# Six plain weight blocks and ten windows of seven products, with weight scales from sums of magnitudes

**Profiler page.** How to read it: one execution, slowest core, us unless ns; L and a number is a source line. 1 busy time by engine, 2 the same in 40 slices (tenths; PEclk the granted TensorE clock), 3 DMA queues, 4 the chain that set the end, 5 groups by cost and what they waited for, 6 DMA issues and landing times.

```text
span 956.6 us, 12915 instructions
## 1 busy us (share of the span) xinstructions
PE 900.2 (94%) x4746; PEld 423.3 (44%) x4746; DVE 742.7 (78%) x1099; ACT 393.7 (41%) x403; POOL 178.0 (19%) x157
## 2 busy tenths in 40 slices
PE   0589999999999989999999999999999999999995
PEld 0234444444455446544444444444444444444442
DVE  7987665987898999879988986563987876978832
ACT  2556757897854544323233232112323323313311
POOL 0014233574234740000000000000011111111011
PEclk9989999999999989999999999999999999999998
DMA  7887988899889300054444443586237399824111
GB/s 292 318 312 269 322 293 274 327 324 299 272 267 387 137 1 1 19 184 173 186 167 187 143 154 132 207 318 224 96 108 246 107 296 299 266 100 170 40 66 55
DMA packets 73018, 192.19 MB, mean 201 GB/s; under 512 B 8192, under 2 KB 22528, under 8 KB 71936
## 3 DMA queue, kind: packets, MB, share of 16 engines
q1 hardware_dynamic: 68000, 175.15, 52.5%
q0 software_dynamic: 4960, 16.26, 4.9%
HBM read 132.66 MB, written 58.72 MB: 200 GB/s over the span
## 4 chain that ended last, share of the span: by engine, by line
PE 74%; DVE 17%; issue 3%; ACT 3%; DMA 1%; POOL 1%; DVEq 0%; POOLq 0%; ACTq 0%; SPq 0%
PE ps L1554 21%; PE ps L1797 10%; PE ps L1796 10%; PE ps L1795 10%; PE ps L1700 7%; PE ps L1701 7%; PE ps L1702 7%; DVE XY L1026 2%; DVE RX L1387 2%; DVE bnst L956 1%; DVE R L1226 1%; DVE wst L1219 1%; DVE RX L1390 1%; DVE RX L1037 1%; ACT R L795 1%
## 5 line engine op out<-in xcount | busy, mean ns | idle before, releaser
L1700 PE MATMUL ps<-XY,R 128*128 128x512 f16 x512 | 194.8, 381 | 2.9 <-DVE XY L1076 1.7
L1701 PE MATMUL ps<-XY,R 128*128 128x512 f16 x512 | 194.8, 380 | 0.0
L1702 PE MATMUL ps<-XY,R 128*128 128x512 f16 x512 | 194.8, 380 | 0.0
L1795 PE MATMUL ps<-XY,R 128*128 128x512 f16 x448 | 169.8, 379 | 0.0
L1796 PE MATMUL ps<-XY,R 128*128 128x512 f16 x448 | 169.8, 379 | 0.0
L1797 PE MATMUL ps<-XY,R 128*128 128x512 f16 x448 | 169.8, 379 | 0.0
L1554 PE MATMUL ps<-R,RQ 128*128 128x512 f16 x512 | 113.3, 383 | 3.5 <-DVE XY L1004 3.3
L904 ACT ACTIVATE acc<-acc,rsel,bnst 128x512 f32<-128x512 f32 x32 | 26.1, 814 | 160.7 <-DVE acc L1501 160.7
L1554 PEld LDWEIGHTS ps<-R,RQ 128*128 128x128 f16 x512 | 50.0, 99 | 66.7 <-issue 5.0
L1700 PEld LDWEIGHTS ps<-XY,R 128*128 128x128 f16 x512 | 50.4, 98 | 61.9 <-issue 2.7
L1702 PEld LDWEIGHTS ps<-XY,R 128*128 128x128 f16 x512 | 50.3, 98 | 60.9 <-issue 0.8
(11 more groups left out here) (190 smaller groups left out, 1327.3 us busy)
## 6 DMA issues: line engine op xcount, KB each, us to landing
RC<-in_ctx_t SPq DMA_DIRECT2D x64, 512.0 KB, 5.5
XY<-in_x SPq DMA_DIRECT2D x16, 1024.0 KB, 7.7
XY<-in_xT SPq DMA_DIRECT2D x32, 512.0 KB, 7.5
y_kept<-XY SPq DMA_DIRECT2D x32, 512.0 KB, 6.9
mixed_rows<-RX SPq DMA_DIRECT2D x16, 1024.0 KB, 4.1
RX<-in_w_t SPq DMA_DIRECT2D x32, 512.0 KB, 5.5
RQ<-y_kept SPq DMA_DIRECT2D x34, 256.0 KB, 2.7
halves_kept<-XY SPq DMA_DIRECT2D x4, 2048.0 KB, 15.4
```

The lines of the kernel that those rows point to most:

```text
L1700: pe.matmul(acc, w_hi[s][:, k, :], hi, start=(k == 0), stop=False)
L1701: pe.matmul(acc, w_hi[s][:, k, :], lo, start=False, stop=False)
L1702: return pe.matmul(acc, w_lo[s][:, k, :], hi, start=False, stop=(k == NK - 1))
L1795: pe.matmul(acc, p_hi[i][:, k, :], hi, start=(k == 0), stop=False)
```

**Timings so far.**

| | before |
|---|---|
| measured time, median of 3 | 956.22 us |
| the profiled execution's own time | 958.37 us |
| span of its trace | 956.6 us |
| TensorE matmul busy | 900.2 us, 94% |
| VectorE busy | 742.7 us, 78% |
| ScalarE busy | 393.7 us, 41% |
| GpSimd busy | 178.0 us, 19% |
| chain that ended last | TensorE 74%, VectorE 17%, issue 3%, ScalarE 3% |

**Computes.**

```python
def fake_quant(x, scale, zp):
    q = clip(round(x / scale + zp), 0, 255)
    return (q - zp) * scale

# x: 2 x 1024 x 2048, ctx: 2 x 2048 x 2048, weight: 2048 x 2048, centroids: 64 x 2048
x = x + matmul(fake_quant(layernorm(x)), fake_quant(ctx))
h = layernorm(x)
hits = softmax(h @ centroids.T / 0.1, axis=-1) > 0.01
query_sel, cluster_sel = any(hits, axis=1), any(hits, axis=0)
dense = h @ weight.T + bias
x = x + where(query_sel[:, None] & cluster_sel[assignments][None, :], dense, 0)
```

**Change tried.**

`OP` goes from 8 to 6, so `NW` from 8 to 10, and the units stand behind other tiles. The scale of a weight block is taken from a sum of magnitudes that ScalarE accumulates, in place of VectorE's maximum (for the first two blocks the maximum stays). The very last tile is put together in another order. TensorE takes its branch on the zero points once, ahead of the first transposes, in place of two branches further on.

```diff
-        OP = 8
+        OP = 6
...
-        UNIT_AT = {n: u for u, n in enumerate([3] + [GA * o + g for o in range(1, OP - 3) for g in range(GA - 1)]
-                                              + [GA * (OP - 3), N0, N0 + 1])}
+        UNIT_AT = {n: u for u, n in enumerate([3] + list(range(GA, GA + 3)) + list(range(2 * GA, N0 + 4)))}
...
# GpSimd
-                    pool.wait_ge(pmax_ready, w + 1)
-                    pool.partition_all_reduce(pair_w[w % 2][:, 1:2], pair_w[w % 2][:, 0:1], P,
+                    pool.wait_ge(pmax_ready, 2 * w + 2)
+                    pool.partition_all_reduce(pair_w[w % 2][:, 1:3], pair_w[w % 2][:, 6:8], P,
...
# ScalarE
+            def bound_w(o, s):
+                act.wait_ge(w_in[s], 16 * (o // 2 + 1))
+                wait(act, wmax_ready, o - 2)
+                act.activation(xu8[:, :], w_f[s], ACT.Abs, accum_out=wst[:, s, 0:1]).then_inc(wmax_ready, 1)
...
+            bound_w(2, 0)
             exp(1)
...
+            bound_w(3, 1)
             mask_tile(1, 0)
...
             for o in range(2, OP - 2):
                 for g in range(GA):
                     mask_and_unit(o, g)
+                    if g == 1:
+                        bound_w(o + 2, o % 2)
                 high_w(o + 2, o % 2)
+
+            def bound_pair(w):
...
+                for blk in range(4):
+                    act.wait_ge(raw_in[blk], 16 * (w + 1))
...
+                for h in range(2):
+                    wait(act, pmax_ready, 2 * w + h)
+                    act.activation(xu8[:, :], raw[:, h * D:(h + 1) * D], ACT.Abs,
+                                   accum_out=pair_w[w % 2][:, 6 + h:7 + h]).then_inc(pmax_ready, 1)
...
             for half in range(2):
+                if half == 1:
+                    bound_pair(0)
...
             for w in range(NW):
+                bound_pair(w + 1)
...
-                mask_sum(w, 3)
-                part_high(w + 1, 6)
+                if w < NW - 1:
+                    mask_sum(w, 3)
+                    part_high(w + 1, 6)
+                else:
+                    n = NTILES - 1
+                    o = PIECES[n][1]
+                    act.wait_ge(sum_ready, NP * w + 5)
+                    act.wait_ge(final_step, n - 1)
+                    act.activation(t_out[n % 2], s2_sb, ACT.Identity, scale=pair_osc[w % 2][:, o % 2:o % 2 + 1],
+                                   bias=rsel[:, 1, o:o + 1]).then_inc(masked_ready, 1)
# VectorE
-            max_w(2, 0)
...
-            max_w(3, 1)
...
             for o in range(2, OP - 2):
                 out_scale(o, o % 2)
-                max_w(o + 2, o % 2)
                 for g in range(GA):
                     finish_and_mix(o, g)
                 scale_w(o + 2, o % 2)
                 low_w(o + 2, o % 2)
-
-            def pair_max(w):
...
-                dve.tensor_reduce(pair_w[w % 2][:, 0:1], raw_w.rearrange("p s m -> p (s m)"), AX.X, ALU.max,
-                                  apply_absolute_value=True).then_inc(pmax_ready, 1)
...
-            pair_max(0)
...
-                pair_max(w + 1)
...
-                add_product(w, 6, 6, s2_sb, t[3], m + 3)
-                part_low(w + 1, 6)
-                finish(m + 3)
-                pair_out_scale(w + 1)
+                if w < NW - 1:
+                    add_product(w, 6, 6, s2_sb, t[3], m + 3)
...
+            n = NTILES - 1
...
+            dve.wait_ge(masked_ready, n + 1)
+            dve.tensor_tensor(t, t, q, ALU.mult).then_inc(last_step, 1)
...
+            dve.tensor_tensor(u, u, t, ALU.add).then_inc(last_step, 1)
+            dve.wait_ge(product_ready, products_of(NW - 1, 6))
+            dve.wait_ge(last_step, 2)
+            dve.scalar_tensor_tensor(out=t, in0=product_bank(NW - 1, 6), scalar=pair_osc[(NW - 1) % 2][:, o % 2:o % 2 + 1],
+                                     in1=q, op0=ALU.mult, op1=ALU.mult).then_inc(last_step, 1)
+            dve.wait_ge(last_step, 3)
+            dve.tensor_tensor(u, u, t, ALU.add).then_inc(final_step, 1)
# TensorE
-            pe.wait_ge(consts, 5)
-            for t in range(PEEL):
-                transposes(t, t % 2, t % 4)
-
             def batch0(frac):
 
+                pe.wait_ge(consts, 5)
+                for t in range(PEEL):
+                    transposes(t, t % 2, t % 4)
...
-            either(batch0)
-            either(batch1)
+            def both(frac):
+                batch0(frac)
+                batch1(frac)
+
+            either(both)
```

**Estimate beforehand.** TensorE sets the feed-forward time as long as VectorE feeds it, and VectorE falls behind: 956.2 - 10.3 - 1.6 + 2.9 + 19.5 and about 1 us for store waits give 967.7 us; range 962 to 975 us, slower 90%.

**Effect.** The edit cost 2.2% of the run time.

| | after the change |
|---|---|
| measured time, median of 4 | 978.17 us (972.92 to 981.08) |
| ratio to the kernel before | 1.0221, 95% interval 1.0197 to 1.0244 |
| the profiled execution's own time, and span | 972.92 us, 971.1 us |
| TensorE matmul busy | 889.3 us, 92% |
| VectorE / ScalarE / GpSimd busy | 729.4 / 451.8 / 185.5 us |

The change makes the kernel slower by 22 us. TensorE has 48 matmuls fewer (4,698 in place of 4,746), and yet it ends 15.2 us later in the traces (last matmul at 961.69 us, before at 946.49).

The account below looks back on a forecast made before the run.

Parts of the forecast that it names:

- should just fit: Plain tiles behind block 5's start: VectorE's later backlog, last unit's store and first pair's load fit into four tiles; no added time.
- Two windows for two blocks save 48 matmuls, 10.3 us: Feed-forward part on TensorE: two plain blocks (384 matmuls) become two windows of seven products (336), 10.3 us less.
- Block 5's weights come some 19.5 us late: Plain blocks: VectorE's units delay block 5's weights to about 534 us; TensorE wants them at 514, waiting some 19.5 us.
- Block 4's weights cost 2.9 us more than before: Ahead of block 4: VectorE loses two maximum searches, 2.2 us each, gains one unit; TensorE waits another 2.9 us.
- The shorter last tile saves some 1.6 us: End of the kernel: the 0.82 us mask and one 0.70 us pass go, some 1.6 us with gaps.
- The branch at the head is worth nothing that counts: Head of the kernel: TensorE's changed branch brings nothing that counts in the time.
- The strongest way to the other side: Plain blocks: VectorE gains on its backlog early enough for block 5; only savings remain, about 944.5 us; faster given 7%.
- About 1 us allowed for units that wait for their stores: Mixing units: about 1 us added to the sum because units wait for their stores.

**Why the prediction had the direction right and the size wrong.**

The main cause: sixteen mixing units, one every 8.8 us, have to be done before the first of the seven products can begin, and the cut from eight plain blocks to six takes away two of the blocks under which VectorE had time for them. VectorE ends the last unit at 565.7 us, and its store, the first pair's load, the sums and the mixing put the first product at 594.55 us. Fed without a break from 482.3 us, the eight last plain tiles of 48 x 0.216 = 10.4 us would have let TensorE begin it at 565. With eight plain blocks and all else of the change kept the kernel took 950.67 us, with six 978.17. With most of the additions at the end of each unit left out, the last unit ended 8.7 us sooner, the first product began 8.8 us sooner and the kernel was 11.1 us faster.

The step that failed is that VectorE's backlog, the last unit's store and the first pair's load "should just fit" into the plain tiles that are left, so that nothing is lost behind block 5 (blocks are counted from 0). The first two windows of seven products lost 4.4 us to waits in the first trace of the changed kernel; in a second one 4.6 us, and 2.6 more to slow matmuls behind them. The steps of the forecast, one by one:

- *Two windows for two blocks save 48 matmuls, 10.3 us.* Right: 4,698 matmuls in place of 4,746, at 0.216 us.
- *Block 5's weights come some 19.5 us late.* Right in size, 18.0 us, in part by luck: VectorE took 41.7 us from the low half of block 4 to that of block 5, 1.4 more than forecast, but TensorE, slowed by half clock, also came there 2.8 us later. And it is not a cost that can be taken out by itself. With those weights moved ahead of two units the wait went to 0.64 us, TensorE stood 21.8 us ahead of the first product, and the kernel took 977.11 us.
- *Block 4's weights cost 2.9 us more than before.* Mis-sized: 4.8 us more (5.76 against 0.98). From block 2 to block 4 VectorE lost 4.8 us on the trace before. Two searches for a maximum were counted as a gain of 2.2 us each; a search had taken 2.28, but in its place VectorE stood 0.85 us for the tile that ScalarE masks.
- *The rest just fits into the last four plain tiles.* This step failed. The first product's first low half was ready at 594.49 us, and TensorE, its last plain matmul begun at 594.11, came just then; but only because TensorE itself was late by then. And the second window's weights hung on a tile's store that took 14.94 us beside the load of the mixed rows: TensorE stood 3.6 us ahead of the second window, and in the first 0.8 us for that load itself.
- *The sum had no term for the clock.* After its two waits TensorE made 26 steps from matmul to matmul at 0.43 us in place of 0.216, 5.2 us; 6.9 us in the second trace. Little of that counts by itself ahead of the first product: 2.8 us fell before block 5's weights were there and only shortened that wait, and the first product's weights were not ready before 594.49 us. The 2.6 us behind the second window's wait in the second trace do count.
- *The shorter last tile saves some 1.6 us.* From the last matmul to the end the traces show 0.7 us less than before (9.4 against 10.1), and 1.7 less with eight plain blocks.
- *The branch at the head is worth nothing that counts.* Right for the time: alone it gave 955.94 us, ratio 0.9995 (0.998 to 1.0009), although TensorE's first attention matmuls start 3.7 us earlier with it.
- *The strongest way to the other side, block 5 ready in time and 944.5 us* (its own terms give 944.3). Wrong as a way: with block 5 ready in time the kernel stayed at 977.11 us, for the first product is bound behind it.

The forecast had +11.5 us, the medians give +21.9. The first trace is of the shortest run, 972.92 us; the second is of a run of 979.33, nearer to the median, and its terms give +20.4 of the +20.9 us between its span and that of the trace before: block 3 done 3.8 us earlier (no term in the forecast), the added waits for block 4 4.5 (2.9) and block 5 19.3 (19.5), slow matmuls 6.9 (none), the first two windows 4.6 (none), the matmuls saved -10.4 (-10.3), the end -0.7 (-1.6). About 1 us allowed for units that wait for their stores shows as no term of its own.

Along the time axis the forecast went wrong late. Its steps, block 5's weights at 534 us and six tiles of 10.4 us behind them, put the first product at about 596 us; it began at 594.55 and, in the second trace, at 598.18. So the early start, the wait for block 4 and the slow matmuls nearly cancel up to there, which the forecast did not foresee, and most of what it lacks lies in the first two windows and at the end. Why the second trace reached block 4 3.5 us later than the first stays open.

**What to carry to other kernels.**

When a stage that covers another engine's work is shortened, work out the end of that covered work, with its stores, loads and scales, before counting what the stage saves: here 10.4 us of matmuls were bought with some 33 us of waiting and slow matmuls. A wait named in a profile is where a delay shows, and moving one producer ahead shows quickly whether it is also its cause. Give each long wait of TensorE the price of the slow matmuls behind it, unless they only bring TensorE later to the next wait.

**What the runs showed of the hardware.**

- A TensorE that has stood 5.8 or 18.0 us goes on at half clock, 0.43 us from matmul to matmul in place of 0.216: 26 steps, 5.2 us, in the first trace after the change. Behind a wait of 3.6 us it kept full clock there; behind the same wait of 3.7 us in the second trace it made 13 steps at half clock.
- One branch taken ahead of the first transposes in place of two further on, with the load of the flag that it reads, starts the first attention matmuls at 33.43 in place of 37.10 us, though the rows of ScalarE that they follow end at 33.38 and 33.17. The Trainium skill, "Runtime: NRT & Kernel Launch", Instruction fetch mechanics, says that a taken branch can force a fetch of its target before the engine goes on. The 3.7 us could be such a stall, but no run shows the fetch itself or parts it from the load of the flag.
- A 256 KB store of a tile, 3.6 us as a median between 400 and 570 us, took 14.94 us when 8 MB of loads had been issued from the same queue just ahead of it, and 15.51 us in the second trace.
